# Attention scores of two heads on the two 64-row halves of TensorE

**Profiler page.** How to read it: one execution, slowest core, us unless ns; L and a number is a source line. 1 busy time by engine, 2 the same in 40 slices (tenths; PEclk the granted TensorE clock), 3 DMA queues, 4 the chain that set the end, 5 groups by cost and what they waited for, 6 DMA issues and landing times.

```text
span 1342.0 us, 25793 instructions
## 1 busy us (share of the span) xinstructions
PE 1220.5 (91%) x8360; PEld 1010.9 (75%) x8360; DVE 733.5 (55%) x1513; ACT 491.6 (37%) x981; POOL 703.3 (52%) x990
## 2 busy tenths in 40 slices
PE   3499999999999999978999999999999999999950
PEld 3366666666666666648899999999999999999950
DVE  5577777777787776656433344333443333433564
ACT  1045454545454545454322333223333233332310
POOL 3342425252626260467765667656676556751675
PEclk9599999989998999989999999999999999999985
DMA  4855746354544444432312221123111221101366
GB/s 105 231 187 168 218 117 176 79 165 101 155 110 141 124 125 115 152 130 61 100 60 73 98 64 56 62 68 103 63 57 58 72 99 66 58 24 37 99 211 221
DMA packets 82343, 147.94 MB, mean 110 GB/s; under 512 B 9263, under 2 KB 59832, under 8 KB 78142
## 3 DMA queue, kind: packets, MB, share of 16 engines
q1 hardware_dynamic: 64576, 111.37, 29.1%
q0 software_dynamic: 7936, 26.60, 5.8%
q10 hardware_dynamic: 9728, 8.67, 2.0%
HBM read 93.05 MB, written 53.61 MB: 109 GB/s over the span
## 4 chain that ended last, share of the span: by engine, by line
PE 34%; POOL 9%; issue 6%; DVE 1%; POOLq 0%; DMA 0%; DVEq 0%
PE ps L77 33%; POOL al L1447 4%; POOL wp_lo L1483 1%; DVE raw L1383 1%; POOL wg_lo L1483 1%; PE ps L1220 1%; POOL wf_hi L1500 1%; POOL wg_hi L1500 1%; POOL wp_hi L1478 0%; POOL wf L1483 0%; POOL wg_hi L1478 0%; POOL wf_lo L1483 0%; POOL wp_lo L1500 0%; POOL wf_hi L1478 0%; DMA wg_hi<-slot_outputs,slot_all 0%
## 5 line engine op out<-in xcount | busy, mean ns | idle before, releaser
L1447 POOL TENSOR_TENSOR al<-hid,ah 128x384 fp32r<-128x384 f32 (+1 forms) x176 | 187.4, 1065 | 234.3 <-DVE ah L1364 234.3
L1316 ACT ACTIVATE fc<-ps,b_fc 128x384 f32<-128x384 f32 (+1 forms) x192 | 115.5, 602 | 451.5 <-PE ps L77 450.4
L1411 DVE SCALAR_TENSOR_TENSOR gated<-ps,b_gate,fc 128x384 f32<-128x384 f32 (+1 forms) x192 | 123.3, 642 | 235.1 <-PE ps L77 216.5
L778 DVE TENSOR_REDUCE mx<-ps 128x2 f32<-128x256 f32 (+3 forms) x256 | 206.4, 817 | 55.1 <-PE ps L405 53.5
L574 ACT ACTIVATE probs<-ps 128x512 f32<-128x512 f32 (+1 forms) x256 | 125.3, 541 | 68.6 <-PE ps L431 67.3
L405 PE MATMUL ps<-kst,qst 65*128 65x256 f32 (+2 forms) x512 | 149.5, 375 | 0.0
L1398 DVE TENSOR_TENSOR o_sb<-ps,b_proj 128x256 f32<-128x256 f32 x80 | 33.9, 424 | 176.3 <-PE ps L77 176.3
L566 ACT ACTIVATE probs<-ps 128x256 f32<-128x256 f32 (+1 forms) x128 | 62.6, 490 | 155.2 <-PE ps L422 154.7
L442 PE MATMUL ps<-probs,v_sb 128*32 128x512 f32 (+3 forms) x1024 | 98.8, 459 | 15.0 <-DVE v_sb L806 15.0
L898 POOL TENSOR_TENSOR rope_c<-qk_b,rope_table 128x512 f32<-128x512 f32 x32 | 41.7, 1302 | 133.6 <-ACT qk_b L602 133.4
L1305 ACT ACTIVATE hid<-gated 128x384 f32<-128x384 f32 (+1 forms) x192 | 102.8, 535 | 2.0 <-DVE gated L1411 1.3
(11 more groups left out here) (178 smaller groups left out, 2561.5 us busy)
## 6 DMA issues: line engine op xcount, KB each, us to landing
qk_parts<-hilo SPq DMA_DIRECT2D x32, 512.0 KB, 3.2
qst<-qk_parts SPq DMA_DIRECT2D x64, 256.0 KB, 4.8
kst<-qk_parts SPq DMA_DIRECT2D x64, 256.0 KB, 5.3
slot_tokens<-zeros POOLq DMA_DIRECT2D x12, 816.0 KB, 5.5
rows<-slot_tokens SPq DMA_DIRECT2D x24, 384.0 KB, 3.7
slot_outputs<-o_sb SPq DMA_DIRECT2D x72, 128.0 KB, 1.7
raw<-in_wf SPq DMA_DIRECT2D x8, 1024.0 KB, 5.2
raw<-in_wg SPq DMA_DIRECT2D x8, 1024.0 KB, 7.7
```

Of the source, the lines that this page charges most:

```text
L778: V.reduce_max(mx[:, g % 2, i, 2 * pr:2 * pr + 2], both[:, :, 0:P * (i + 1)], AXX)\
L1316: A(fc[:, hc % 2, 0:width], ps[:, FC + hc % 2, 0:width], ACT.Identity, bias=b_fc[:, e, hc:hc + 1]).then_inc(fc_out, 1)
L1411: V.scalar_tensor_tensor(gated[:, hc % 2, 0:width], ps[:, GATE + hc % 2, 0:width], b_gate[:, e, hc:hc + 1], fc[:, hc % 2, 0:width], ALU.ad ...
L1447: G.tensor_tensor(al[:, at, 0:width], hid[:, hc % 2, 0:width], ah[:, at, 0:width].bitcast(F32), ALU.subtract).then_inc(al_done, 1)
```

**Old kernel.**

- median of 3 runs: 1347.82 us (1342.91 to 1352.19)
- profiled execution: 1343.88 us, span 1342.0 us
- PE busy: 1220.5 us (91%), 8360 matmuls
- PEld (weight loads): 1010.9 us (75%)
- VectorE / ScalarE / GpSimd busy: 733.5 / 491.6 / 703.3 us
- mean granted clock of TensorE: 0.96

**Reference program.**

```python
# x: 8 x 512 x 256
x = x + attn(layernorm(x))       # attention, below
x = x + ffn(layernorm(x))        # top-2 of 8 experts, not touched by the change

q, k = rope(q), rope(k)          # 16 heads, d_head 16
scores = einsum('bhqd,bhkd->bhqk', q, k) / sqrt(d_head)
scores = where(causal, scores, -inf)
out = einsum('bhqk,bhkd->bhqd', softmax(scores), v)
```

**Change tried.** The three products that matter of a head's four (rounded by rounded, rest by rounded, rounded by rest) are stacked on 48 rows, with the row of ones and of maxima as the 49th. The first head of a pair has partitions 0 to 48, the second 64 to 112. The mask is added in two matmuls a head with 64 rows each (`pick_bf` selects 64 of the 128 output rows): one of 128 columns and one of the 64 columns that the other half of the triangle needs. The heads' matmuls alternate between the row halves, and each head has a PSUM bank of its own in all slots. Pass 2 has one release and one exponential for each pair in all eight slots, on banks 4 and 5; before, slots 0 to 3 had one for each head on these banks, and slots 4 to 7 one for each pair, on bank 4 or 5 in turn. Loading a group's stack takes eight transfers, for four.

```diff
-        PAIRED, TILES2 = 4, 12
+        TILES2 = 8
...
-        qst = sb("qst", [ROWS, NG, GH, T], F32R)
-        kst = sb("kst", [ROWS, NG, GH, T], F32R)
+        qst = sb("qst", [P, NG, PAIRS, T], F32R)
+        kst = sb("kst", [P, NG, PAIRS, T], F32R)
...
 # load_stack
-                for i in range(2):
-                    q = rt["qk"][b, 0, :, group, :].rearrange("c (d h) t -> d c (h t)", h=GH)
-                    k = rt["qk"][b, 1, i, group, :].rearrange("(d c h) t -> d c (h t)", h=GH, c=1)\
-                        .to_broadcast([DH, 2, GH * T])
-                    for stack, src in ((qst, q), (kst, k)):
-                        rows = stack[2 * DH * i:2 * DH * (i + 1), g].rearrange("r h t -> r (h t)").bitcast(F32)
-                        sp.dma_start(rows, src).then_inc(ld_stack[g], 16)
+                for hh in range(2):
+                    q = rt["qk"][b, 0, :, group, :].rearrange("c (d p h) t -> h c d p t", p=PAIRS, h=2)[hh]
+                    k = rt["qk"][b, 1, :, group, :].rearrange("c (d p h) t -> h c d p t", p=PAIRS, h=2)[hh]
+                    row = HALF * hh
+                    sp.dma_start(qst[row:row + 2 * DH, g].bitcast(F32), q).then_inc(ld_stack[g], 16)
+                    sp.dma_start(qst[row + 2 * DH:row + 3 * DH, g].bitcast(F32), q[0]).then_inc(ld_stack[g], 16)
+                    sp.dma_start(kst[row:row + 2 * DH, g].bitcast(F32), k[0:1].to_broadcast([2, DH, PAIRS, T]))\
+                        .then_inc(ld_stack[g], 16)
+                    sp.dma_start(kst[row + 2 * DH:row + 3 * DH, g].bitcast(F32), k[1]).then_inc(ld_stack[g], 16)
...
 # pass1
                 width = max(2 * P, P * (i + 1))
-                banks = scores1(u, width)
-                if i < 2:
-                    mm(ps[:, S1 + 2 * (u % 2), :].rearrange("p (h k) -> p h k", h=2)[:, :, bass.ts(i, P)], ident_bf[:],
-                       causal_bf[:].unsqueeze(1).to_broadcast([P, 2, P]), start=True, stop=False, skip_group_check=True)
-                else:
-                    for bank in banks:
-                        mm(bank[:, bass.ts(i, P)], ident_bf[:], causal_bf[:], start=True, stop=False, skip_group_check=True)
-                for hh, bank in enumerate(banks):
-                    h = 2 * pr + hh
-                    last = mm(bank, qst[0:MROW, g, h, bass.ts(i, P)], kst[0:MROW, g, h, 0:width],
+                bank = [ps[:, S1 + 2 * (u % 2) + hh, :] for hh in range(2)]
+                for hh in range(2):
+                    half = slice(HALF * hh, HALF * (hh + 1))
+                    mm(bank[hh][:, bass.ts(i, P)], pick_bf[half, 0], causal_bf[half, 0],
+                       start=True, stop=False, skip_group_check=True)
+                for hh in range(2):
+                    half = slice(HALF * hh, HALF * (hh + 1))
+                    mm(bank[hh][:, P * i + HALF:P * (i + 1)], pick_bf[half, 1], causal_bf[half, 1, HALF:P],
+                       start=False, stop=False, skip_group_check=True)
+                for hh in range(2):
+                    rows = slice(HALF * hh, HALF * hh + MROW)
+                    last = mm(bank[hh][:, 0:width], qst[rows, g, pr, bass.ts(i, P)], kst[rows, g, pr, 0:width],
                               start=False, stop=True, skip_group_check=True)
                 last.then_inc(p1_done, 1)
...
 # pass2, likewise; its new half
+                wait(pe, exp_done, TILES2 * t + u)
+                at = P * j - q0
+                for hh in range(2):
+                    half = slice(HALF * hh, HALF * (hh + 1))
+                    mm(ps[:, S2 + hh, at:at + P], pick_bf[half, 1], later_bf[half, 1],
                        start=True, stop=False, skip_group_check=True)
+                for hh in range(2):
+                    half = slice(HALF * hh, HALF * (hh + 1))
+                    mm(ps[:, S2 + hh, at:at + HALF], pick_bf[half, 0], later_bf[half, 0, 0:HALF],
+                       start=False, stop=False, skip_group_check=True)
+                for hh in range(2):
+                    rows = slice(HALF * hh, HALF * hh + ROWS)
+                    last = mm(ps[:, S2 + hh, 0:T - q0], kst[rows, g, pr, bass.ts(j, P)], qst[rows, g, pr, q0:T],
+                              start=False, stop=True, skip_group_check=True)
+                last.then_inc(p2_done, 1)
...
 # exps, its new form for all u
+                wait(act, p2_done, TILES2 * t + u + 1)
+                if pr == 0:
+                    wait(act, pv_done, 4 * t + j - 1)
+                A(probs[:, j % 2, 2 * pr:2 * pr + 2, P * j:T], ps[:, S2:S2 + 2, P * j - q0:T - q0], ACT.Exp,
+                  scale=float(DH) ** -0.5).then_inc(exp_done, 1)
```

More of the change, by code:

```diff
@@ L23 @@
 NP = 4
-ZROW = NP * DH
-MROW = ZROW + 1
+HALF = P // 2
+MROW = (NP - 1) * DH
 ROWS = MROW + 1
+PAIRS = GH // 2
 SLOTS = 8
@@ L45 @@
 IDENT = 2 * T
-CAUSAL = IDENT + P
-LATER = CAUSAL + P
-TRI = LATER + P
+PICK = IDENT + P
+CAUSAL = PICK + 2 * P
+LATER = CAUSAL + 2 * P
+TRI = LATER + 2 * P
 RANK = TRI + P
@@ L131, in attention_phase @@
         rt["ident"] = ident
-        ident_bf = sb("ident_bf", [P, P], BF16)
-        causal_bf = sb("causal_bf", [P, P], BF16)
-        later_bf = sb("later_bf", [P, P], BF16)
+        pick_bf = sb("pick_bf", [P, 2, P], BF16)
+        causal_bf = sb("causal_bf", [P, 2, P], BF16)
+        later_bf = sb("later_bf", [P, 2, P], BF16)
         tri_bf = kept.take("tri_bf", [P, P], BF16)
@@ L334, in send_max @@
                 wait(sp, p2_done, TILES2 * (s - 4))
-                sp.dma_start(qst[MROW:MROW + 1, (g - 1) % 4].bitcast(F32), negmax[:, (g - 1) % 2, :].bitcast(F32))\
-                    .then_inc(ld_max, 16)
+                for hh in range(2):
+                    row = HALF * hh + MROW
+                    sp.dma_start(qst[row:row + 1, (g - 1) % 4].bitcast(F32), negmax[hh:GH:2, (g - 1) % 2, :].bitcast(F32))\
+                        .then_inc(ld_max, 16)
             def body_slot(b, g, u):
@@ L392, in pass1 @@
                 if u == 0:
-                    wait(pe, ld_stack[g], 64 * (b + 1))
+                    wait(pe, ld_stack[g], 128 * (b + 1))
                 wait(pe, red_done, 8 * s + u - 1)
                 width = max(2 * P, P * (i + 1))
-                banks = scores1(u, width)
-                if i < 2:
-                    mm(ps[:, S1 + 2 * (u % 2), :].rearrange("p (h k) -> p h k", h=2)[:, :, bass.ts(i, P)], ident_bf[:],
-                       causal_bf[:].unsqueeze(1).to_broadcast([P, 2, P]), start=True, stop=False, skip_group_check=True)
-                else:
-                    for bank in banks:
-                        mm(bank[:, bass.ts(i, P)], ident_bf[:], causal_bf[:], start=True, stop=False, skip_group_check=True)
-                for hh, bank in enumerate(banks):
-                    h = 2 * pr + hh
-                    last = mm(bank, qst[0:MROW, g, h, bass.ts(i, P)], kst[0:MROW, g, h, 0:width],
+                bank = [ps[:, S1 + 2 * (u % 2) + hh, :] for hh in range(2)]
[10 more added lines that the diff above has]
+                    last = mm(bank[hh][:, 0:width], qst[rows, g, pr, bass.ts(i, P)], kst[rows, g, pr, 0:width],
                               start=False, stop=True, skip_group_check=True)
@@ L412, in pass2 @@
                 if u == 0:
-                    wait(pe, ld_max, 16 * (t + 1))
+                    wait(pe, ld_max, 32 * (t + 1))
                 q0 = min(P * j, T - 2 * P)
[L415 to L419, removed]
-                       start=True, stop=False, skip_group_check=True)
[L421 to L425, removed]
@@ L426, in pass2 @@
-                for hh in range(2):
[L427 to L432, removed]
+                wait(pe, exp_done, TILES2 * t + u)
@@ L434, in pv @@
+                for hh in range(2):
[3 more added lines that the diff above has]
+                last.then_inc(p2_done, 1)
             def pv(t, bt, g, j):
-                wait(pe, exp_done, tiles2(t, 2 * j + 1, 1))
+                wait(pe, exp_done, TILES2 * t + 2 * j + 2)
                 if j == 0:
@@ L775, in body_slot @@
                     i, pr = u // 2, u % 2
-                    both = ps[:, S1 + 2 * (u % 2):S1 + 2 * (u % 2) + 2, :] if i > 1 else \
-                        ps[:, S1 + 2 * (u % 2), :].rearrange("p (h k) -> p h k", h=2)
-                    V.reduce_max(mx[:, g % 2, i, 2 * pr:2 * pr + 2], both[:, :, 0:P * (i + 1)], AXX)\
+                    V.reduce_max(mx[:, g % 2, i, 2 * pr:2 * pr + 2],
+                                 ps[:, S1 + 2 * (u % 2):S1 + 2 * (u % 2) + 2, 0:P * (i + 1)], AXX)\
                         .then_inc(red_done, 1)
@@ L835, in _ @@
             dve.wait_ge(ld_w, 16 * 13)
-            V.tensor_copy(ident_bf[:], ident).then_inc(made, 1)
-            V.tensor_copy(causal_bf[:], consts[:, CAUSAL - 2 * T:CAUSAL - 2 * T + P]).then_inc(made, 1)
-            V.tensor_copy(later_bf[:], consts[:, LATER - 2 * T:LATER - 2 * T + P]).then_inc(made, 1)
+            for to, at in ((pick_bf, PICK), (causal_bf, CAUSAL), (later_bf, LATER)):
```

(16 more changed lines are left out.)

**Effect.** Run time went up by 3.5%.

The changed kernel takes 1394.4 us, median of 10 runs (1386.17 to 1401.14), against 1346.85 us for the kernel before in the same series: 1.035 times as long (95% interval 1.032 to 1.037). The profiled execution spans 1401.4 us, for 1342.0 us.

A forecast was written before the change was run, and what follows sets the result against it. TensorE was taken to set the attention stage's pace: 3.4 us a group saved, less about 1, 0.8 and 0.4 us, leaves 1.2 us, times 32, 38 us. From 1347.8 that gives about 1310 us, range 1275 to 1345.

The forecast's parts named there:

- 2.2 us given back: Attention stage, per head group: about 1 us for array changes, 0.8 us for the exponential, some 0.4 us for VectorE's maxima.
- If the halves run side by side: Mask and score products on TensorE: the two heads' row halves overlap, so a group streams 8,704 columns in place of 15,360.
- The prediction's way to a slower kernel: TensorE's row halves do not overlap: 17,408 columns a group, 1 us more, exponential wait 1.8 us; about 1400 us; slower 0.15.
- 8,704 columns take 4.3 us a group, 3.4 us less: Masks and scores of both passes on TensorE: about 4.3 us a group in place of about 7.7 us.
- the gain of 1.2 us a group that the prediction had left: Attention stage: what remains of the saved streaming after the costs, 1.2 us a group, times 32, 38 us.
- About 1 us a group for changes between row halves and the whole array: TensorE changes array shape around nearly every piece and every probability product, taken as about 1 us a group.
- 0.8 us a group for the shared exponential, 0.4 us for VectorE: Next pair's masks wait for an exponential freeing both banks, 0.8 us a group; waits for VectorE's maxima, some 0.4 us.
- windows of 62 us: Attention stage: a batch taken as 62 us, four head groups of about 15.5 us each.
- the 87%: VectorE, busy 46.17 of 62 us before, would stand near 87% of a 13.3 us group.

**Why the prediction was wrong.**

The prediction said 1310 us: 3.4 us less streaming for each of 32 head groups, 2.2 us given back, the rest gain. The kernel took 1394.4 us, for 1346.85 before. Two of its steps failed: the new loads stood in the sum at nothing, which is why the kernel became slower, and the saving of the products was taken too large, which is why it is hardly faster with the loads mended.

**The main cause: a term that the sum did not have.** The prediction priced matmuls, exponentials and maxima, and let the new loads of the stacks pass. The change stacks the rounded parts and the rests as 32 rows in the order part, channel, so the outermost dimension of a transfer's source is 2, where it was 16. These transfers go so slowly that the 16-row transfers behind them hold SyncE's queue for 1.7 to 2.5 us each, and twice for 4.5 and 6.5 us, where an issue took 0.59 us. From 44 to 58 us, while the stacks are loaded, the DMA engines have a mean busy share of 0.27 and move 95 GB/s; before, it was 1.04, which is all the time, and 251 GB/s. The first row of maxima, behind the loads in the same queue, leaves at 84.9 us and not at 62.1. By 101 us TensorE has waited 12.9 us for it (no such wait is listed before) and 27.6 us for stacks (13.8 before). In the next batch it waits 5.3 us more for a stack, and then it works from 130 to 160 us at 1.2 GHz, the lower level, where the kernel before has 2.4 GHz. It is 39.6 us late after two batches.

Three runs isolate this. With the same bytes in 16-row transfers and nothing else changed the changed kernel takes 1349.8 us; with the channel outermost in the same eight transfers, 1343.5 us (this kernel is the one with mended loads below); and the kernel before, with its query rows put in the order part, channel (and its key rows loaded by two 16-row transfers), goes from 1346.9 to 1445.9 us. The size of the pieces is not it: the first of these runs keeps the 2 KB pieces, the last has pieces of 8 KB.

The Trainium skill, "DMA: Bandwidth & Descriptors", section "Why a DMA increments its semaphore by 16 and not by 1", gives the rule behind it: a transfer is split over the largest number of engines up to 16 that divides the outermost dimension of both its sides. By that rule 32 rows against 2 parts run on 2 engines, and 16 or 32 rows against 16 channels on 16. The three runs agree with it, and so does a stretch of the last of them in which hardly anything but such loads is moving (84 to 94 us): the mean busy share of the 16 DMA engines is 0.12 there, and two of 16 would be 0.125.

**"If the halves run side by side": right.** Pass 1 of a slot with 512 columns takes 0.42 us for 0.64 us, 3.4 columns a nanosecond for 2.0. The prediction's way to a slower kernel, halves that do not overlap, 1400 us, came near the time by luck: the halves do overlap, and the time was lost elsewhere.

**"8,704 columns take 4.3 us a group, 3.4 us less": too good.** The step scaled the time of the widest pass-1 slot by columns. But a slot has a part that does not shrink. Pass 2 of 256 columns, up to the probability products behind it, took 0.46 us with the whole array; with halves and mended loads it takes 0.39 us:

```profile
420.43 0.23 PE L420 MATMUL ps<-later_bf,pick_bf 64*128 64x128 bf16 x2
...
420.82 0.85 PE L440 MATMUL ps<-probs,v_sb 128*32 128x384 f32 x8
```

Added up from start to start over four batches in the middle of the stage (a batch is four head groups), the masks and scores take 26.8 us of a batch with mended loads, for 34.6 before. That is 1.95 us a group and not 3.4. The missing 1.45 us are more than the gain of 1.2 us a group that the prediction had left.

**"About 1 us a group for changes between row halves and the whole array": of the right kind, 0.6 us.** Timeline of TensorE, four whole-array transposes and the masks after them, in the kernel before:

```profile
319.50 0.65 PE L448 MATMUL ps<-consts_sb,xn 128*128 128x128 f32 x4
319.99 0.28 PE L402 MATMUL ps<-causal_bf,ident_bf 128*128 128x128 bf16 x2
```

And in the changed kernel with the channel outermost:

```profile
423.03 0.66 PE L446 MATMUL ps<-consts_sb,attn 128*128 128x128 f32 x4
423.62 0.23 PE L398 MATMUL ps<-causal_bf,pick_bf 64*128 64x128 bf16 x2
```

The half-array masks begin 0.59 us after the transposes, the whole-array masks 0.49 us after. The Trainium skill, "TensorEngine Tiling (Array Packing)", section "Tiling Modes", says that a change of the tiling mode drains TensorE; these rows agree in that the change costs 0.10 us, but they do not show the drain itself. A batch has 25 such changes from other whole-array work to masks, nearly all with 0.09 or 0.10 us more, and by the same adding up that work takes 23.1 us of a batch for 20.7: 2.4 us, 0.6 us a group. No run took the changes alone away.

**"0.8 us a group for the shared exponential, 0.4 us for VectorE": a smaller wait, and no gain from removing it.** TensorE's idle time in a batch grew from 2.9 to 6.5 us (mean of the four batches). 2.2 us of the growth, 0.55 us a group, are waits for exponentials, which the kernel before does not have there; the rest are short waits for other results of VectorE and ScalarE, of which hardly any is a wait for maxima (0.05 us). The prediction had taken windows of 62 us for batches; a batch of the kernel before lasts 69.5 us, and VectorE is busy for 77% of a batch after the change (52.5 of 68.4 us), not for the 87% that this step went by. With one exponential and one release a head, on mended loads, the wait falls to 0.8 us, but pass 2 becomes 2.5 us longer in a batch, and the time is 1344.0 us for 1343.5. With half of VectorE's maxima left out it is 1345.2 us.

**Where the rest of the gain went.** Of the 1.95 us a group that are saved, some 0.35 us remain by these sums (batches of 68.2 us for 69.7). With mended loads the last copy of the values comes 7 us earlier than before the change (539.8 for 546.8 us), but the first product of the experts starts at 605.7 us for 604.9, and the span ends only 0.5 us earlier (1341.5 for 1342.0). So the 7 us are given back between the last copy and the experts, where pass 1 has ended and the slots of pass 2 are bare. That stretch, before and then with mended loads:

```profile
546.80:604.90 58.10, 51.16 (x390) 31.97 (x388) 34.93 (x71) 28.00 (x60) 34.94 (x34) 0.94 0.43 144
```

```profile
539.80:605.70 65.90, 55.19 (x498) 30.29 (x496) 31.33 (x71) 28.15 (x46) 35.80 (x34) 0.79 0.39 133
```

TensorE waits 5.4 us for the exponentials there (545 to 625 us; 0.7 us before), and its granted clock is 0.79 for 0.94. Within the stretch the kernel with mended loads has this row, at the lower level nearly throughout:

```profile
583.00:603.00 20.00, 16.43 (x100) 9.25 (x96) 3.90 (x14) 5.64 (x11) 13.70 (x10) 0.52 0.38 122
```

What the rows show is the clock; that the idle time ahead of it brought it down is argued.

**What to carry to other kernels.**

When a change re-orders the rows of a load, price the load by its outermost dimension as well as by its bytes; the bytes of a group's stack fell by a quarter here, from 1 MB to 768 KB, and the loads became the bottleneck of the first batches. Look at what stands behind a load in the same queue: here a small transfer that TensorE needed soon came 23 us late behind the large ones issued ahead of it. And a saving in columns is worth only what the start-to-start time of a slot gives up, which here was 0.22 us in the widest slot and 0.07 us in a narrow one.

**What the runs showed of the hardware.**

The issue of a transfer can itself be the wait: an issue that takes 0.59 us when the transfers ahead are spread held SyncE's queue for 1.7 to 2.5 us behind transfers of outermost dimension 2, while the mean busy share of the DMA engines was only 0.20 (66 to 80 us). The two longest holds, 6.45 and 4.46 us, fell in stretches in which GpSimd's own transfers were moving as well (share 0.72 from 59 to 65 us).

Moving little but such loads, the 16 DMA engines had a mean busy share of 0.12 and carried 51 GB/s.

Going from the whole array to a row half cost TensorE about 0.10 us more from start to start than staying with the whole array (0.59 for 0.49 us behind four transposes).

Idle time was followed by a second price: 30 us at 0.50 of the clock with TensorE busy 9.65 to 9.97 us of each 10, after a stretch in which it was busy 4.43 of 10.
